# Batch 0's norm beside the weight splits, and another order of row scores inside the units of a convolution-attention-expert kernel

**Trace summary.** The page is one execution under the profiler, slowest core; times in us unless marked ns, Lnnn a source line. Parts: engine busy times, 40 slices in busy tenths (PEclk is TensorE's granted clock), DMA queues, the critical chain, the costliest instruction groups (busy, mean ns, idle before and its releaser), DMA issues. The chain is left out here.

```text
span 3015.7 us, 41414 instructions
## 1 busy us (share of the span) xinstructions
PE 2816.1 (93%) x14360; PEld 1837.9 (61%) x14360; DVE 1732.4 (57%) x3134; ACT 1602.7 (53%) x2826; POOL 460.8 (15%) x333
## 2 busy tenths in 40 slices
PE   4888999999999999999999998899999999999998
PEld 3434555555555554554554543678888888888886
DVE  3554555555555555555555553556666666666665
ACT  2354555555555555555555555445555555555554
POOL 3131222222222221221221213100000000000000
PEclk9999999999999999999999999899999999999999
DMA  3012114114114113113113114000100000010000
GB/s 110 21 37 71 22 22 109 26 22 112 23 22 106 29 22 93 42 22 96 39 22 97 23 43 147 28 29 8 36 33 16 35 7 35 7 42 35 7 21 14
DMA packets 40499, 130.51 MB, mean 43 GB/s; under 512 B 6777, under 2 KB 16129, under 8 KB 35073
## 3 DMA queue, kind: packets, MB, share of 16 engines
q1 hardware_dynamic: 36112, 112.59, 13.7%
q0 software_dynamic: 4208, 15.73, 2.1%
HBM read 43.89 MB, written 33.55 MB: 26 GB/s over the span
## 5 line engine op out<-in xcount | busy, mean ns | idle before, releaser
L1474 DVE TENSOR_REDUCE row_max<-bank 128x1 f32<-128x512 f32 x1024 | 659.1, 685 | 520.8 <-PE bank L863 519.1
L1230 ACT ACTIVATE prob<-bank 128x512 f32<-128x512 f32 x1024 | 555.9, 594 | 259.0 <-PE bank L913 254.2
L893 PE MATMUL bank<-prob,v 128*32 128x512 f32 x2048 | 505.6, 616 | 0.0
L893 PE MATMUL bank<-prob,ones 128*32 128x512 f32 x2048 | 505.0, 615 | 0.0
L863 PE MATMUL bank<-stack 96*128 96x512 f32 x1024 | 426.0, 466 | 80.4 <-DVE row_max L1474 32.8
L913 PE MATMUL bank<-stack 98*128 98x512 f32 x1024 | 393.5, 453 | 30.8 <-ACT prob L1230 20.9
L863 PEld LDWEIGHTS bank<-stack 96*128 96x128 f32 x1024 | 176.3, 191 | 372.5 <-DVE row_max L1474 177.7
L1928 ACT ACTIVATE z<-z,norm_shift,norm_scale 128x512 f32<-128x512 f32 x256 | 199.2, 778 | 264.4 <-DVE h_lo L1978 260.7
L1917 ACT ACTIVATE z<-z,norm_shift,norm_scale 128x512 f32<-128x512 f32 x256 | 199.0, 777 | 231.5 <-DVE h_lo L1963 166.6
L1963 DVE TENSOR_TENSOR h_lo<-z,h_hi 128x512 fp32r<-128x512 f32 x256 | 176.6, 690 | 230.3 <-ACT h_hi L1919 230.1
L913 PEld LDWEIGHTS bank<-stack 98*128 98x128 f32 x1024 | 189.1, 193 | 131.1 <-ACT prob L1230 68.1
(11 more groups left out here) (238 smaller groups left out, 4507.4 us busy)
## 6 DMA issues: line engine op xcount, KB each, us to landing
stack<-qk_parts SPq DMA_DIRECT2D x192, 256.0 KB, 5.0
xin<-x SPq DMA_DIRECT2D x8, 1024.0 KB, 5.5
x<-x SPq DMA_DIRECT2D x8, 1024.0 KB, 4.9
tokens_after_attention<-x SPq DMA_DIRECT2D x8, 1024.0 KB, 3.9
x_normed<-tokens_normed SPq DMA_DIRECT2D x8, 1024.0 KB, 4.8
tokens<-tokens_after_attention SPq DMA_DIRECT2D x8, 1024.0 KB, 4.8
out<-tokens POOLq DMA_DIRECT2D x16, 512.0 KB, 3.2
normed_sum_over_batches<-xn_padded POOLq DMA_DIRECT2D x7, 1024.0 KB, 9.5
```

Source lines behind the costliest of these rows:

```text
L893: last = pe.matmul(O[half][col:col + HD, :], ones[:, 0:HD] if i else v[:, t, h * HD:(h + 1) * HD], prob[:, u % 4, ab, :], start=t == 0, st ...
L1230: act.activation(prob[:, u % 4, ab, :], T[ab].tile[:, :], ACT.Exp, scale=HEAD_SCALE)\
L1474: dve.tensor_reduce(mx[:, h % 2, t, half:half + 1], M[half].tile[:, :], AXX, ALU.max)\
```

**Timings so far.**

| what | value |
|---|---|
| time, median of 3 (lowest to highest) | 3019.23 us (3015.75 to 3020.68) |
| the profiled execution: its time, its span | 3017.26 us, 3015.7 us |
| TensorE (PE) busy | 2816.1 us, 93% of the span |
| VectorE (DVE) busy | 1732.4 us, 57% |
| ScalarE (ACT) busy | 1602.7 us, 53% |
| GpSimd (POOL) busy | 460.8 us, 15% |
| row-score matmul (L863), a half tile | 0.466 us |
| reduction of a half tile (L1474) | 0.685 us |

**Computes.**

```python
# layer 0
x = x + conv_attn(group_norm(x, 32))
#   q, k, v = split(qkv_w @ x + qkv_b)
#   attn = softmax(q k^T / sqrt(32)) v          per head, 1024 x 1024
#   v_diff = L_hat^3 v
#   out = proj_w @ (alpha * attn + (1 - alpha) * v_diff) + proj_b
# layer 1, on tokens
t = x.transpose
t = t + window_attn(layer_norm(t))             # 3 neighbours on each side
t = t + experts(layer_norm(t))                 # gates by softmax, 8 experts of 3 layers with batch norms
```

**Modification.** The first block keeps only loads, GpSimd's constants and masks. VectorE's weight splits, TensorE's bias and window products and ScalarE's copies of them go into the second block: VectorE begins with batch 0's channel statistics, and splits weights behind the group offset. TensorE does the products between the group means and q and k. Batch 0's four q and k pieces go into four banks. Row scores are counted in half tiles, and each unit has four places for them: before the scores, behind the attention products, behind the q and k pieces, behind the window stages. Second-quad pieces come at units 0, 2, 4, 5 (before 0, 2, 4, 7), and the window blocks' stages have a table of units.

```diff
-TURN_AT = NT + 1
-LAST_TURN_AT = UNITS - 2
+TURN_AT = 9
+LAST_TURN_AT = 14
-SECOND_QUAD_AT = dict(zip((0, 2, 4, 7), QK))
+START_BANK = dict(zip(QK, (5, 6, 7, 4)))
+SECOND_QUAD_AT = dict(zip((0, 2, 4, 5), QK))
-FIRST_BLOCK_AT = 8
-BLOCK_STEP = 5
+BLOCKS_AT = ((8, 9, 10, 12, 13), (13, 14, 15, 17, 18), (18, 20, 20, 22, 23), (23, 24, 25, 27, 28), (28, 29, 30, 32, 33),
+             (33, 34, 35, 37, 38), (39, 40, 40, 43, 44), (43, 45, 46, 47, 48), (48, 49, 50, 52, 54))
...
-ROW_TILES = ((2, 1, 0, 2, 1, 1, 2, 1, 1, 1, 0, 1, 1, 2, 0, 0),
-             (0, 1, 1, 2, 1, 1, 2, 1, 1, 1, 0, 2, 2, 1, 0, 0),
-             (0, 0, 2, 2, 1, 1, 1, 2, 1, 0, 0, 2, 2, 2, 0, 0),
-             (0, 0, 2, 2, 2, 2, 1, 2, 1, 0, 0, 2, 1, 1, 0, 0))
+ROW_HALVES = (("2000", "2200", "0200", "0000", "2000", "2200", "2000", "2000", "2002", "0000", "2000", "0000", "2002", "2200", "0000", "0000"),
+              ("0000", "0400", "0202", "0000", "0000", "2001", "2000", "3200", "0202", "0000", "0200", "0200", "0200", "2200", "0000", "0000"),
+              ("0000", "0000", "1210", "2200", "0000", "2200", "0202", "0200", "0000", "2000", "0200", "2200", "2000", "2200", "0000", "0000"),
+              ("0000", "0000", "2202", "0000", "2004", "4002", "0002", "0200", "0002", "0000", "0002", "0200", "0000", "2002", "0000", "0000"))
+EARLY, MIDDLE, BETWEEN, LATE = range(4)
...
             @block.vector
-            def _(dve):
-                link = Link(dve, s_hi, 0)
-                for name, hi, lo, src in (
...
-            @block.tensor
-            def _(pe):
-                pe.wait_ge(s_vb, 1)
...
-            @block.scalar
-            def _(act):
-                act.wait_ge(qk_products, 1)
...
+            def row_halves(to, pair, u, place):
+                for r in ROWS[pair][u][place]:
+                    row_scores(to[0], to[1] + r // (2 * NT), r // 2 % NT, r % 2)
...
                     if pair + 1 < PAIRS or ahead:
-                        to = next_pair(b, pair)
-                        for r in ROWS[pair][u][:-1]:
-                            row_scores(to[0], to[1] + r // NT, r % NT)
+                        row_halves(next_pair(b, pair), pair, u, EARLY)
                     scores(b, pair, u)
...
                         to = next_pair(b, pair)
+                        row_halves(to, pair, u, MIDDLE)
                         if u == TURN_AT:
                             turn(*to)
                         if u == LAST_TURN_AT:
                             turn(to[0], to[1] + 1)
-                        for r in ROWS[pair][u][-1:]:
-                            row_scores(to[0], to[1] + r // NT, r % NT)
...
+                    if pair + 1 < PAIRS or ahead:
+                        row_halves(next_pair(b, pair), pair, u, BETWEEN)
                     if with_post:
                         post(b - 1, n)
+                    if pair + 1 < PAIRS or ahead:
+                        row_halves(next_pair(b, pair), pair, u, LATE)
...
             group_means(0)
+            bias_product()
+            window_products()
             pe.wait_ge(xl_made, CT)
+            pe.wait_ge(s_lo, 1)
             for j in QK:
-                project_qk(0, 0, *j)
+                project_qk(0, 0, *j, at_start=True)
...
             for c in range(CT):
                 channel_stats(0, c)
             channel_means(0)
+            biases()
             group_stats(0)
             group_offset(0)
+            split_weights(1, "w", wh[:, :, :], wl[:, :, :], squares[:, :, 0:3 * C])
+            split_weights(2, "m", mh[:, :, :, :], ml[:, :, :, :],
+                          x2[:, :, :].rearrange("p c n -> p (c n)").rearrange("p (a u m) -> p a u m", a=4, u=FT))
             for j in QK:
-                qk_lo(0, 0, *j)
+                qk_lo(0, 0, *j, at_start=True)
+            split_weights(3, "p", ph[:, :, :], pl[:, :, :], vd[:, :, 0:C])
```

More of the change, by code:

```diff
@@ L43 @@
 ALL_UNITS = PAIRS * UNITS
-TURN_AT = NT + 1
-LAST_TURN_AT = UNITS - 2
+TURN_AT = 9
+LAST_TURN_AT = 14
 QK = ((0, 0), (0, 1), (1, 0), (1, 1))
-SECOND_QUAD_AT = dict(zip((0, 2, 4, 7), QK))
-FIRST_QUAD_AT = dict(zip((2 * UNITS + 2, 2 * UNITS + 4, 2 * UNITS + 6, 2 * UNITS + 10), QK))
+START_BANK = dict(zip(QK, (5, 6, 7, 4)))
+SECOND_QUAD_AT = dict(zip((0, 2, 4, 5), QK))
+FIRST_QUAD_AT = dict(zip((34, 36, 38, 42), QK))
 DRAIN_AT = {NT + 1: 0, 1: 1}
@@ L56 @@
 UNFOLD_COLUMNS_AT = {NT: 0, UNITS + 1: 1}
-STATS_AT = UNITS - 4
+STATS_AT = 11
 MEANS_AT = STATS_AT + 1
@@ L72 @@
 TAIL_WEIGHTS = (5, 6, 7)
-FIRST_BLOCK_AT = 8
-BLOCK_STEP = 5
-LAST_NORM_AT = FIRST_BLOCK_AT + BLOCK_STEP * (NBLK - 1) + 6
+BLOCKS_AT = ((8, 9, 10, 12, 13), (13, 14, 15, 17, 18), (18, 20, 20, 22, 23), (23, 24, 25, 27, 28), (28, 29, 30, 32, 33),
+             (33, 34, 35, 37, 38), (39, 40, 40, 43, 44), (43, 45, 46, 47, 48), (48, 49, 50, 52, 54))
+LAST_NORM_AT = 55
+assert len(BLOCKS_AT) == NBLK and LAST_NORM_AT > BLOCKS_AT[-1][-1]
 def post_stages():
@@ L97, in post_stages @@
             put("dve_early", n + half + 7, "normed", (ln, half))
[L98 to L112, removed]
+    for j, (project, project_v, scores, turn, values) in enumerate(BLOCKS_AT):
+        put("pe", project, "project", (j,))
+        put("act_early", project + 1, "project", (j,))
+        put("pe", project_v, "project_v", (j,))
+        put("act_early", project_v + 1, "project_v", (j,))
+        put("pe", scores, "scores", (j,))
+        put("dve_early", scores + 1, "mask", (j,))
+        put("act", scores + 1, "exp", (j,))
+        put("dve", scores + 1, "inverse", (j,))
+        put("act_early", scores + 2, "probs", (j,))
+        put("pe", turn, "turn", (j,))
+        put("act_early", turn + 1, "turn", (j,))
+        put("pe", values, "values", (j,))
+        put("dve_early", values + 1, "residual", (j,))
+    for j in range(1, NBLK):
+        assert BLOCKS_AT[j - 1][2] < BLOCKS_AT[j][0] and BLOCKS_AT[j - 1][4] < BLOCKS_AT[j][1]
     for who in at:
@@ L120, with half_places @@
 POST = post_stages()
-ROW_TILES = ((2, 1, 0, 2, 1, 1, 2, 1, 1, 1, 0, 1, 1, 2, 0, 0),
[3 rows of a table removed]
-ROWS = [[range(sum(tiles[:u]), sum(tiles[:u + 1])) for u in range(UNITS)] for tiles in ROW_TILES]
-assert all(sum(tiles) == 2 * NT and sum(tiles[:TURN_AT]) >= NT and not sum(tiles[LAST_TURN_AT:]) for tiles in ROW_TILES)
+ROW_HALVES = (("2000", "2200", "0200", "0000", "2000", "2200", "2000", "2000", "2002", "0000", "2000", "0000", "2002", "2200", "0000", "0000"),
[3 rows of a table added]
+EARLY, MIDDLE, BETWEEN, LATE = range(4)
+def half_places(units):
+    first, places = 0, []
+    for unit in units:
+        ranges = []
+        for count in unit:
+            ranges.append(range(first, first + int(count)))
+            first += int(count)
+        places.append(ranges)
+    assert first == 4 * NT
+    assert places[TURN_AT][MIDDLE].stop >= 2 * NT and places[LAST_TURN_AT][MIDDLE].stop == 4 * NT
+    return places
+ROWS = [half_places(units) for units in ROW_HALVES]
 FREE, FREE_DMA = 1, 16
@@ L300, in attention_phase @@
                              "pbias_ready", "feat_zero", "feat_zeroed"))
-        mask_made, qk_biases, qk_products, qk_copied = (
-            sem(k) for k in ("win_mask_made", "window_qk_biases", "window_qk_products", "window_qk_copied"))
+        mask_made, qk_biases, qk_products, qk_copied, stack_ends = (
+            sem(k) for k in ("win_mask_made", "window_qk_biases", "window_qk_products", "window_qk_copied", "stack_ends_made"))
         with nc.Block() as block:
@@ L353, in _ @@
                 cut(win_mask[:, 2, :], ALU.is_ge, FAR, N - (NBLK - 1) * BLK + WIN - 1, [[-1, P]], 0)
-                pool.sem_inc(mask_made, 1)
-            @block.vector
-            def _(dve):
-                link = Link(dve, s_hi, 0)
-                for name, hi, lo, src in (
[L360 to L383, removed]
@@ L426, in max_keys @@
                 for u in range(UNITS):
[L427 to L433, removed]
+                    for place, halves in enumerate(ROWS[pair - 1][u]):
+                        if place == BETWEEN and u == TURN_AT:
+                            keys[0].append(("turn", 2 * pair))
+                        if place == BETWEEN and u == LAST_TURN_AT:
+                            keys[1].append(("turn", 2 * pair + 1))
+                        for r in halves:
+                            keys[r % 2].append(("rows", 2 * pair + r // (2 * NT), r // 2 % NT))
             return keys
@@ L621, in turn @@
                             sp.wait_ge(t_stored, FREE_DMA + b * 16)
+                        else:
+                            sp.wait_ge(s_lo, 2)
                         sp.dma_start(x2[:, :, :], x_v[b]).then_inc(x_again, 16)
@@ L811, in three, with project_qk @@
                 return last
-            def project_qk(b, quad, which, half):
+            def project_qk(b, quad, which, half, at_start=False):
                 use = K[0] if (quad, which, half) == (0, 1, 1) else K[1]
@@ L816, in project_qk @@
                 n = slice(half * HALF, (half + 1) * HALF)
```

(131 more changed lines are left out.)

**Effect.** The edit saved 2.1% of the run time.

The changed kernel took 2955.92 us (median of 4 runs, 2953.2 to 2960.16), the kernel before beside it 3017.72 us (3015.75 to 3020.68): a ratio on record of 0.9786, 95% interval 0.9772 to 0.9799 (the two medians divided give 0.9795). The profiled execution took 2954.91 us, with a span of 2953.3 us.

What follows compares the result with a forecast made beforehand. A chain through all engines was taken to bound the first 59 us, TensorE the eight batches behind, with only its idle time to be had. Sum: 3019 - 11 (front) - 9 - 10 + 6 = 2995 us, between 2975 and 3012.

Steps and rivals of the forecast that it cites:

- the length of the batches: Batches: TensorE's idle time was read from 100 to 1230 us, with 48.7 us of it before row scores.
- the two row-score terms: Batches, TensorE's idle time before row scores: 9 us off for the split, 10 us off for reductions.
- the split of the transposed maxima: Batches: no row scores right behind a transpose any more, so 9.2 us of TensorE's waiting go.
- the reductions: Batches: row scores wait 19.5 us on reductions; half tiles in twos should save half, 10 us.
- +6 us for waits that only move elsewhere: Batches: 6 us added for runs of four or eight half tiles that still wait and for moved waits.
- the wait before the transposes: Batches: 9.6 us, expected to stay because the last row scores still stand one unit ahead.
- busy time taken as fixed: Eight batches: TensorE is the limit and only its idle time can be had.
- The front, -11 us forecast: First 59 us: statistics 8 us earlier, two waits of 3 us gone; row scores near 48 instead of 59.14.
- the two waits between the q and k pieces: Front: waits of 1.65 and 1.57 us, taken away by four banks for q and k, 3 us.
- the moved work would fit into waits of the chain: Front: work moved out of the first block fits into waits of the same chain; no cost was priced.
- The prediction's strongest rival: Batches: TensorE waits 30 us more on reductions and exponentials, outweighing the gains; about 3028 us; slower had chance 0.06.

**Why the prediction was right in direction and wrong in size.**

The kernel got faster, as forecast, but by 62 us, where the sum gave 24.

**The main cause.** In the six full batches of the loop a batch fell from 226.8 to 216.7 us, 60.5 us together: 41.0 us of TensorE's idle time and 19.4 us of its busy time. The new order of the row scores, with the statistics of the next batch's norm one unit earlier (unit 11 instead of 12), carries most of it: with these two put back alone the changed kernel took 3013.6 us, 58 us more. In four kernels with the new front, the new rows and statistics alone took 34 us off (3015.3 to 2981.5 us), the new units of the window stages and second quad another 26 us on top (to 2955.9 us), and these units without the new rows only 1.7 us (3015.3 to 3013.6 us; 7.5 by the ratios). The new rows with the statistics at unit 12 were not run, so rows and statistics aren't told apart.

**The step that failed first: the length of the batches.** The prediction read TensorE's idle time from 100 to 1230 us and took that for all the batches. They run to 1858 us, where the last batch's projection begins. The page of the kernel before showed it: 80.4 us of idle time ahead of the row scores over the whole run, 48.7 us in the stretch that was taken. In that stretch the two row-score terms, 9 us for the split of the transposed maxima and 10 us for the reductions, were right in sum: the idle time before row scores fell there from 48.7 to 29.4 us, by 19.3 us. That the sum agreed is partly luck, for the split gave 6.5 us, the reductions 6.2, and 6.6 came from releasers that the prediction hadn't priced. Over the whole run the idle time before row scores fell by 32.8 us, 14 us more than the two terms; of the three steps named here this is the smallest.

**The second: +6 us for waits that only move elsewhere.** The prediction added 6 us for longer runs of half tiles and for moved waits. In the changed kernel the other waits shrank instead, by 14.8 us over the six batches (41.0 us of idle time less 26.2 before row scores): before scores by 6.6 us, before the window values by 8.6, before the transposes of the maxima by 2.8, while two small ones rose by 2.3 and 1.2. The prediction held the wait before the transposes to be fixed, and didn't count the others. That is 21 us from the forecast. The doubt wasn't baseless. In the changed kernel with the old order and only the tile of unit 9 moved ahead of the transpose, the 9.5 us on the split vanished, and the transposes waited 9.3 us instead of 1.6. And with the old order alone the statistics at unit 11 made TensorE wait 16.9 us before the group means, while its idle time in all stayed that of the kernel before (87.0 and 87.7 us). Only with all the tables together did the idle time fall to 46.65 us.

**The third: busy time taken as fixed.** The prediction said that only idle time can be had. But 19.4 us of the 60.5 are busy time with the same matmuls, 12.4 us of it in the score matmuls (295.5 to 283.1 us for 768). Over the six batches of the kernel before a pair of score matmuls right behind row scores took 0.69 us on average, and behind the window scores 0.81 us. Two pairs of that kernel, each with what stands ahead of it:

```profile
1224.21 1.03 PE L863 MATMUL bank<-stack 96*128 96x512 f32 x2
1225.08 0.63 PE L913 MATMUL bank<-stack 98*128 98x512 f32 x2
...
1249.51 0.58 PE L1015 MATMUL bank<-xn_padded,squares_or_block 128*120 128x120 f32 x4
1250.17 0.99 PE L913 MATMUL bank<-stack 98*128 98x512 f32 x2
```

The first follows row scores, the second the window scores. In the new order 38 of a batch's 64 pairs follow row scores, before 23. The kernels in between agree: with 27 such pairs (old rows, new window stages, statistics at unit 12) the 768 score matmuls were busy 292.1 us, with 36 (new rows, old window stages) 287.1 us. That is a reading of the traces; no run isolated what makes the difference, and since matmul ends are modelled, part of it may belong to the neighbours. The Trainium skill says on the page Perfetto Trace Analysis, section Identifying the Most-Contended Engine, that TensorE's matmul busy share is not a good measure of how close a kernel is to roofline, because pipelined instructions look smaller in the trace. The trace agrees that the share isn't the limit: with TensorE 93% busy at least 19 us could be had inside the busy part.

**The front, -11 us forecast.** The mechanism was right: the block ended with its last transfer, the statistics began 7.8 us earlier (17.98 against 25.78 us), the two waits between the q and k pieces were gone, the first row scores began 9.3 us earlier (49.83 against 59.14 us), and the sums of the first half of the first pair were drained 8.6 us earlier (121.0 against 129.6 us). With the old front put back alone the changed kernel took 2965.3 us, 9.4 us more. What failed is that the moved work would fit into waits of the chain at no cost; two things kept the gain below 11 us. VectorE's split of the diffusion weights now ran beside GpSimd's split of the normed input, which took 6.92 us instead of 4.64. And VectorE's fill of the stacks' ends held up the first reductions, a wait of 2.21 us. On the kernel before, the new front alone gave a ratio of 0.9989 (0.9972 to 1.0006), which is not told from none, though the next batch began 8.6 us earlier in its profile.

**Where the front's lead went in the profile of the changed kernel.** At the next batch's start only 0.65 us of the 8.6 us were left, because the mean granted clock of TensorE in the rest of batch 0 was 0.92 instead of 0.99, and that stretch 173.3 instead of 165.4 us long. The front isn't the cause: with the old front and the new batches it was 174.0 us at 0.92, with the new front and the old batches 165.0 us at 0.99. Why the clock was lower there stays open. Of the eight kernels profiled, the three with the statistics at unit 12 (two of them with the new front) had 0.98 to 0.99 in that stretch, the five with them at unit 11 had 0.92 to 0.96; with one profile of each that is a sign, no proof.

**The prediction's strongest rival** (clustered half tiles and moved stages make TensorE wait 30 us more, 3028 us) didn't come true: TensorE's idle time fell. With the old rows and the new stages and statistics the kernel took 3038.1 us, slower than before, but not by that mechanism: over the six batches TensorE was idle 87.0 us, no more than before, and busy 1290.1 us instead of 1273.0.

**What to carry to other kernels.**

Before pricing a wait per repetition, find from a marker where each repetition begins and ends, count the repetitions, and hold the sum against the whole run's row on the page. Tables that share three engines are one change: one of them alone can be worth next to nothing (the window stages 1.7 us) or harm (with the statistics at unit 11 and the old rows 18 us over the kernel before), and the gain of the other grows when both fit (the rows with the statistics 34 us with the old window table, 58 us with the new one). A retimed step, like the statistics at unit 11, must be read with what its engine does in that unit.

**What the runs showed of the hardware that was not expected.**

VectorE and GpSimd slowed each other in this kernel when both worked on tensors in on-chip memory. VectorE's subtraction for the diffusion weights (two inputs, 128 x 2048) took 2.29 us with GpSimd idle and 4.32 us beside GpSimd's subtraction, which itself went from 4.64 to 6.92 us for its two instructions. The times alone add up to 6.93 us, as much as the two took together, as if the engines had taken turns. Before:

```profile
12.96 2.29 DVE L367 TENSOR_TENSOR diffusion_lo<-x,diffusion_hi 128x2048 fp32r<-128x2048 f32 x1
17.92 2.50 DVE L383 CAST stack<-minus_one 32x1024 fp32r<-32x1024 f32 x4
...
35.01 4.64 POOL L676 TENSOR_TENSOR xn_lo<-xin,xn_hi 128x1024 fp32r<-128x1024 f32 x2 [3.62 <-ACT xn_hi L1183]
...
53.60 4.66 POOL L680 TENSOR_TENSOR fold_lo<-xin,fold_hi 128x1024 fp32r<-128x1024 f32 x2 [4.20 <-ACT fold_hi L1194]
```

In the changed kernel, beside the rows of its front above:

```profile
45.09 5.18 POOL L637 TENSOR_TENSOR fold_lo<-xin,fold_hi 128x1024 fp32r<-128x1024 f32 x2 [1.17 <-ACT fold_hi L1193]
```

Also the fill of the stacks' ends, four copies of one broadcast column, went from 2.50 us alone to 6.83 us beside GpSimd's split of the folded input, which took 5.18 instead of 4.66 us; together they took 6.94 us, and alone 7.16. The Trainium skill has a reason on the page GPSIMD Engine Reference, section Key points: GpSimd shares its interfaces to SBUF with VectorE, and contends with VectorE's instructions that have two SBUF inputs or run in a two-port mode. The trace agrees for the two-input subtractions (4.32 against 2.29 us); that the copies ran in such a mode no run here shows.
